# Feed-forward of two cross-attention layers: activated tile in two buffers, next batch's transposition ahead of the last two down products

### What is the reference?

```python
def _L1_xattn_ref(x, media, media_mask, ln_q_g, ln_q_b, Wq, Wkv, Wo, attn_gate, ln_ff_g, ln_ff_b, W1, W2, ff_gate):
...
    DIM = 512
...
    FF_INNER = 4 * DIM
    B, N_TOK, N_LAT = (4, 512, 64)
...
    x = x + jnp.tanh(attn_gate) * attn_out
    h = layernorm(x, ln_ff_g, ln_ff_b)
    h = jax.nn.gelu(h @ W1, approximate=False) @ W2
    x = x + jnp.tanh(ff_gate) * h
    return x
```

### What was edited?

`hT` has two buffers, used by the parity of the block, and VectorE waits before the split of block j for the down product of block j - 2 instead of j - 1. TensorE runs the next batch's transposition straight behind the last up product, and then the last two down products; before, only the last down product stood behind it. The weight slots of the feed-forward are declared as 32 instead of 34; slots 32 and 33 were never used.

```diff
-SLOTS = 34
+SLOTS = 32
...
-            hT = [sb(f"hT_{n}", [P, 512], F32R, scopes) for n in ("hi", "lo")]
+            hT = [sb(f"hT_{n}", [P, 2, 512], F32R, scopes) for n in ("hi", "lo")]
...
                 def down(j, n):
                     pe.wait_ge(operand_ready, n + j + 1)
                     w2 = weights((f"w2_{l}", j))
                     for t in range(T):
-                        last = mm3(y_psum[:, t, :], cut(hT, slice(None), slice(t * P, (t + 1) * P)), w2,
+                        last = mm3(y_psum[:, t, :], cut(hT, slice(None), j % 2, slice(t * P, (t + 1) * P)), w2,
                                    j == 0, j == FF - 1)
                     last.then_inc(y_done, 1)
...
                     for j in range(1, FF):
                         up(j, n, m)
-                        down(j - 1, n)
+                        if j < FF - 1:
+                            down(j - 1, n)
                     TR(ph, n + FF, m + FF, xn0[ph] + b + 1)
+                    down(FF - 2, n)
                     down(FF - 1, n)
...
                 def hidden(b, n, j):
                     dve.wait_ge(act_out, n + j + 1)
-                    if j:
-                        dve.wait_ge(y_done, y0[ph] + b * FF + j)
-                    step(nc.vector.tensor_copy(hT[0][:], hf[:]))
+                    if j >= 2:
+                        dve.wait_ge(y_done, y0[ph] + b * FF + j - 1)
+                    step(nc.vector.tensor_copy(hT[0][:, j % 2, :], hf[:]))
                     settle()
-                    nc.vector.tensor_tensor(hT[1][:], hf[:], hT[0][:].bitcast(F32),
+                    nc.vector.tensor_tensor(hT[1][:, j % 2, :], hf[:], hT[0][:, j % 2, :].bitcast(F32),
                                             ALU.subtract).then_inc(operand_ready, 1)
```

### What does the profiler show before the change?

The page is one execution under the profiler, slowest core; times in us unless marked ns, Lnnn a source line. Parts: engine busy times, 40 slices in busy tenths (PEclk is TensorE's granted clock), DMA queues, the critical chain, the costliest instruction groups (busy, mean ns, idle before and its releaser), DMA issues.

```text
span 3168.3 us, 38970 instructions
## 1 busy us (share of the span) xinstructions
PE 2739.0 (86%) x12882; PEld 2238.7 (71%) x12883; DVE 1628.4 (51%) x3491; ACT 815.3 (26%) x1720; POOL 695.6 (22%) x760
## 2 busy tenths in 40 slices
PE   6988888989998888999998987888886567999977
PEld 5867776777776676777776766777774455888866
DVE  4577666433336666532334664776686765322221
ACT  3222222111112222211111122765672222111111
POOL 6310000700040000420042004443353213200530
PEclk9888888999998988999999998999998788999999
DMA  7300000300010001210011335322331001100211
GB/s 236 107 17 14 7 13 24 90 11 0 0 43 14 14 13 37 61 33 0 0 50 44 113 112 181 118 91 74 99 103 40 14 0 37 33 0 0 67 34 53
DMA packets 153567, 158.07 MB, mean 50 GB/s; under 512 B 44800, under 2 KB 94592, under 8 KB 153472
## 3 DMA queue, kind: packets, MB, share of 16 engines
q1 hardware_dynamic: 106112, 114.33, 12.2%
q10 hardware_dynamic: 47232, 42.42, 4.0%
q0 software_dynamic: 128, 0.13, 0.0%
HBM read 117.52 MB, written 39.32 MB: 50 GB/s over the span
## 4 chain that ended last, share of the span: by engine, by line
PE 63%; DVE 15%; issue 11%; POOL 7%; ACT 2%; DMA 1%; ACTq 0%; DVEq 0%; POOLq 0%
PE ring L507 13%; PE ring L509 13%; PE ring L508 12%; PE y_psum L507 8%; PE y_psum L508 7%; PE y_psum L509 7%; POOL p L471 6%; PE ring L529 1%; DVE bst L1374 1%; DVE pT_lo L1350 1%; DVE oT_lo L1350 1%; DVE mx L1811 1%; DVE sm L1800 1%; DVE sc L1575 1%; DVE xT_hi L1436 1%
## 5 line engine op out<-in xcount | busy, mean ns | idle before, releaser
L439 POOL TENSOR_SCALAR wa_hi<-stage 128x512 fp32r<-128x512 f32 x154 | 102.3, 664 | 1819.6 <-PE ring L509 1259.4
L507 PE MATMUL ring<-xT_hi,wa_hi 128*128 128x512 f32 x764 | 312.4, 409 | 91.2 <-DVE sc L1575 41.5
L509 PE MATMUL ring<-xT_hi,wa_lo 128*128 128x512 f32 x764 | 307.3, 402 | 0.0
L508 PE MATMUL ring<-xT_lo,wa_hi 128*128 128x512 f32 x764 | 307.3, 402 | 0.0
L1656 DVE CAST hT_hi<-hf 128x512 fp32r<-128x512 f32 x128 | 59.8, 467 | 476.5 <-PE y_psum L509 457.6
L507 PEld LDWEIGHTS ring<-xT_hi,wa_hi 128*128 128x128 f32 x764 | 149.6, 196 | 130.5 <-DVE sc L1575 42.3
L471 POOL TENSOR_TENSOR p<-p,rec 128x128 f32<-128x128 f32 (+3 forms) x256 | 183.8, 720 | 237.2 <-DVE rec L1751 235.0
L1160 ACT ACTIVATE hf<-ring 128x512 f32<-128x512 f32 x128 | 76.5, 598 | 602.1 <-PE ring L509 531.6
L441 POOL TENSOR_TENSOR wa_lo<-stage,wa_hi 128x512 fp32r<-128x512 f32 x154 | 209.0, 1357 | 12.8
L509 PEld LDWEIGHTS ring<-xT_hi,wa_lo 128*128 128x128 f32 x764 | 149.5, 196 | 33.9
L508 PEld LDWEIGHTS ring<-xT_lo,wa_hi 128*128 128x128 f32 x764 | 150.1, 196 | 32.1
(11 more groups left out here) (309 smaller groups left out, 7235.0 us busy)
## 6 DMA issues: line engine op xcount, KB each, us to landing
stage<-in_weights SPq DMA_DIRECT2D x228, 256.0 KB, 2.6
q<-scratch_q SPq DMA_DIRECT2D x128, 128.0 KB, 2.6
k<-scratch_k SPq DMA_DIRECT2D x128, 128.0 KB, 2.7
x<-in_x ACTq DMA_DIRECT2D x4, 1024.0 KB, 6.4
scratch_v<-v_out_hi ACTq DMA_DIRECT2D x16, 256.0 KB, 2.0
scratch_v<-v_out_lo ACTq DMA_DIRECT2D x16, 256.0 KB, 2.1
scratch_q<-qk_out_hi ACTq DMA_DIRECT2D x16, 256.0 KB, 2.3
scratch_q<-qk_out_lo ACTq DMA_DIRECT2D x16, 256.0 KB, 2.5
```

What stands on the lines that cost most here:

```text
L507: nc.tensor.matmul(o, l[0], r[0], start=first, stop=False)
L508: nc.tensor.matmul(o, l[0], r[1], start=False, stop=False)
L509: return nc.tensor.matmul(o, l[1], r[0], start=False, stop=last)
```

### What were the times without the change?

| what | value |
|---|---|
| median of 3 runs | 3174.2 us (3169.24 to 3179.22) |
| the profiled execution, its own time | 3170.18 us |
| its span in the profile | 3168.3 us |
| mean granted TensorE clock over the span | 0.926 |
| TensorE busy over the span | 2739.0 us (86%) |
| VectorE busy | 1628.4 us (51%) |
| stretch 580 to 962 us, within F1: TensorE busy, clock | 361.16 of 382 us, 0.98 |
| stretch 1310 to 1708 us, within F2: TensorE busy, clock | 381.27 of 398 us, 1.00 |
| `hf` GELU on ScalarE, mean of 128 | 598 ns |
| `hT` high, cast on VectorE, mean of 128 | 467 ns |
| `hT` low, subtraction on VectorE, median of 128 | 693 ns |
| all TensorE waits for `hT` low in the span | 20.6 us, 14 times, longest 7.1 us |

### Faster or slower?

Change in run time: -1.1%.

The changed kernel took 3135.4 us (median of four runs, 3131.1 to 3144.4) against 3172.0 us of the kernel before in the same comparison; the ratio is 0.9885 with a 95% interval of 0.9855 to 0.9914, so 27 to 46 us less. The profiled execution of the changed kernel was its slowest one (3144.4 us, span 3142.6); the span of before was 3168.3.

A forecast was written before the change was run, and what follows sets the result against it. The prediction took TensorE to bound both feed-forward stretches (361 of 382 us busy in the first). Gains of 15 (tile waits), 14 (batch ends) and 3 us (clock) sum to 32 us: 3143 us predicted, range 3132 to 3157.

The forecast's parts named there:

- the 0.5 us that the forecast took off there: End of the second feed-forward: loses 0.5 us, since the projections behind it wait for weights released by the last residual.
- The batch's end: Ends of feed-forward batches: two down products (5.5 us) cover the 5.2 us chain, the wait for transposed input goes; gain 14 us.
- each of the six inner ends: Batch ends inside the feed-forwards: 2.4 us open wait goes, 0.5 us is given back at the transposition's fourth bank; 2.0 us each.
- The waits for the tile: TensorE's waits for the activated tile's low half, 20.5 us, nearly all caused by the norm: all but one vanish, gain 15 us.
- the long one: The 7.1 us wait for the activated tile, beside GpSimd's splitting: shrinks by 2 us as the norm starts 2.1 us earlier.
- The clock: Behind waits at two batch ends the clock fell to half for some 4 us; with the waits, perhaps 3 us go.

### Why was the prediction right, and where its steps were off?

**The main cause.** TensorE bounds both feed-forward phases (busy for 358.8 of 379.6 us and 354.1 of 369.0 us before), and the change took away idle time of TensorE: 18.2 us of waits for the next batch's transposed input (`xT`) and 12.3 of 20.5 us of waits for the activated tile (`hT`). It gave back 5.0 us in eight new waits of the transposition and 0.9 us in waits for the residual. The kernel got 32 to 37 us faster in two comparisons (3172.0 to 3135.4 us, 3170.2 to 3138.0 us). The forecast was 3143 us with a range of 3132 to 3157, so both direction and size held. With only the order of TensorE changed the kernel gained 16.3 us, with only the second buffer 11.8 us; each took away its own kind of wait (18.2 and 10.1 us) and left the other nearly as it was. So neither part does the other's work. The smaller declaration of weight slots stood in both of these kernels and was not measured by itself.

**Accounting.** Time from the first to the last GELU of a phase, before and after, against what the rows explain:

| us | F1 | F2 |
|---|---|---|
| waits for the activated tile | 13.2 to 7.7: 5.5 | 7.3 to 0.5: 6.8 |
| waits for xT at three inner ends | 7.5 | 7.5 |
| transposition waits for the last split, 3 x 0.63 | -1.9 | -1.9 |
| waits for the residual | -0.5 | -0.4 |
| two stretches at half clock gone, 2 x 1.7 | 3.4 | 0 |
| sum | 14.0 | 12.0 |
| measured | 14.4 | 12.9 |

Between the phases 3.7 us more went. A wait of 3.2 us for xT before the second attention's first projection is gone, and one more stall of the transposition cost 0.6, so 2.6 us are accounted for. Behind the second phase nothing could be told from chance (1468.0 and 1467.9 us in two profiles before, 1468.4 and 1465.1 after), so the 0.5 us that the forecast took off there were not tested.

In all the three stages lost 31.0 us, of which the rows account for 28.6. The forecast added up to 32. That it came so near is in part luck: its terms for the waits were too high by 2.7 us (tile, 15 against 12.3) and 1.1 us (batch ends, 14 against 12.9 by the rows), and 2.4 us that no row explains stood in for most of that.

**The batch's end: right.** The prediction said that a second down product behind the transposition covers the 5.2 us chain of copies and splits, and that the transposition's fourth bank, which waits for the split of the last block, then stalls 0.5 us. In the changed kernel the last xT split ended at 681.97 us and the two down products at 682.25, 0.3 us of margin, and the stall was 0.63 us. The prediction gave 2.0 us to each of the six inner ends. The rows give 2.5 us less 0.63 for the stall and 0.15 for the residual, a term that it did not have: 1.7 us, besides the clock.

**The waits for the tile: mechanism right, size off.** VectorE normalises the next batch in the middle of each batch (the norm). The prediction had this norm as the cause of nearly all of these waits and let all but one vanish, 15 us with what the long one shrinks. With the norm left out of the kernel before, in all batches but the last of the second phase, 15.1 of 20.5 us went, so the cause was right. What went by the change was 12.3 us. Two terms were mis-sized.
- Waits of 1.1 and 0.5 us stay. They stand in each phase's first block, ahead of any norm, behind ScalarE's load of the GELU table (1.28 us) and the first split; they are there with the norm left out too. The Trainium skill, "ScalarE: Activation LUTs", What ACT_TABLE_LOAD costs, gives about 1283 ns for the load, and the trace agrees. These rows are of the changed kernel, ScalarE:

```profile
583.53 1.28 ACT L1162 ACT_TABLE_LOAD   x1 [13.42 <-PE ring L509]
584.82 0.60 ACT L1162 ACTIVATE hf<-ring 128x512 f32<-128x512 f32 x1
587.66 0.60 ACT L1162 ACTIVATE hf<-ring 128x512 f32<-128x512 f32 x1 [2.24 <-DVE hT_lo L1660]
```

- The 7.1 us wait was to shrink by 2 us and shrank by 0.5 (0.2 in a second profile of the changed kernel). The norm did start 2.0 us earlier in the phase (46.6 to 44.6 us behind the first GELU). But GpSimd splits weights until 57.5 us behind the first GELU before and 57.7 after, and more of the norm now falls under it: the last step, four scalings of 128x512, took 4.12 us in place of 2.89. First the kernel before, then the changed one, then the changed one's second batch, where GpSimd is idle:

```profile
636.31 2.89 DVE L1406 TENSOR_SCALAR xn<-x,mv,rs 128x512 f32 x4
```

```profile
633.43 1.13 DVE L1365 SCALAR_TENSOR_TENSOR nt<-rs,var 128x4 f32<-128x4 f32 x1
...
639.28 4.12 DVE L1408 TENSOR_SCALAR xn<-x,mv,rs 128x512 f32 x4
643.32 0.42 DVE L1658 CAST hT_hi<-hf 128x512 fp32r<-128x512 f32 x1
...
732.90 0.16 DVE L1365 SCALAR_TENSOR_TENSOR nt<-rs,var 128x4 f32<-128x4 f32 x1
...
734.67 2.05 DVE L1408 TENSOR_SCALAR xn<-x,mv,rs 128x512 f32 x4
```

The step that failed is that an earlier start was carried over one to one to an earlier end, while the operations met GpSimd for longer.

**The clock: right in its sum, wrong if taken as a fixed rate.** The prediction gave 3 us to two stretches at half clock behind waits for xT, which were to go with the waits; 3.4 went. No batch end inside either phase fell to half clock in the three kernels with the new order (the change, the order alone, the change without the norm); in the kernel before two did. But a wait's price is not the wait alone. With the norm left out of the kernel before, 15.1 us of tile waits went and the kernel gained only 9.7 us. In the first phase 11.1 us of waits brought 12.2. In the second 4.0 us of waits brought 1.6, and the clock fell to half (3.4 us each, 1.7 of work) behind two batch ends that had kept full clock, each behind a 2.5 us wait for xT that had been there before. With the norm left out of the changed kernel, which has no waits for xT at its batch ends, 6.9 us of waits brought 8.8 us in the first phase: behind the wait the clock had been half, at a price of about 1.7 us, and now it was full. But between the phases 2.8 us of it were given back, where TensorE took 320.2 in place of 314.9 us for the same matmuls; in all that kernel was 8.0 us faster.

The clock also accounts for the whole gaining more than its parts in the second phase (12.9 against 10.3 us): with the second buffer alone two batch ends fell to half clock there, 1.7 us of work each, and in the changed kernel none did. What decides whether a given wait is followed by half clock is not shown. Nor is it shown why the kernel before without the norm gained 13.8 us in the two phases and only 9.7 in all.

### What carries over to other kernels?

When a serial chain of evacuation and splitting is longer than the one product behind it, put work of known length there: measure the chain (5.2 us), count products (2.8 us each), and see what the earlier issue now waits for (0.6 us each time). If that work needs a tile whose buffer is freed by work that it has passed, the second buffer is a condition and not an extra. Here, by the waits in the code (it was not run), the reordering would deadlock with one buffer. The transposition's fourth bank waits for the last block's split, with one buffer this split waits for the down product before the last, and that product now stands behind the transposition. Price a burst of VectorE work by when it runs beside GpSimd, not by its duration elsewhere.

### What did the runs show of the hardware?

- VectorE beside GpSimd's splitting of weights: a 128x4 operation took 1.13 us where it takes 0.16 in the next batch, and the four scalings 4.12 us where they take 2.05. The Trainium skill, "SBUF — State Buffer", Who interferes with whom, says that a VectorE instruction with two inputs in SBUF contends with a GpSimd instruction that reads SBUF, for a shared pair of ports that works as an exclusive lock. The trace agrees for the small operations, which have two such inputs: in the rows below, of the changed kernel's GpSimd and VectorE, the small operation ends at 634.56 and 636.53 us, each 0.02 us behind the end of the GpSimd subtraction that had started before it (634.54 and 636.51).

```profile
633.25 1.29 POOL L441 TENSOR_TENSOR wb_lo<-stage,wb_hi 128x512 fp32r<-128x512 f32 x1
...
635.21 1.30 POOL L441 TENSOR_TENSOR wb_lo<-stage,wb_hi 128x512 fp32r<-128x512 f32 x1
```

```profile
633.43 1.13 DVE L1365 SCALAR_TENSOR_TENSOR nt<-rs,var 128x4 f32<-128x4 f32 x1
...
635.37 1.16 DVE L1365 SCALAR_TENSOR_TENSOR nt<-rs,var 128x4 f32<-128x4 f32 x1
```

- Short waits (2.5 us) at the same place in the same loop were followed by full clock in one kernel and by 3.4 us at half clock in another, although nothing at that place was changed: only work ahead of it had been. A saving ahead of a wait can be paid back in clock behind it. The two kernels are the one before and the same without the norm, and the place is the end of a batch in the second phase: the granted clock over 4 us was 1.00 in the first and 0.57 in the second.
